# Two attention and two expert layers in one kernel: first 512 tokens routed inside the attention, zero stores issued later, last shared expert between the two sets, fetches spread over attention steps

**Profiler page.** One profiled execution on the slowest core, in us unless ns is written; L12 is line 12 of the kernel. 1 busy time (PEld: TensorE's weight loads), 2 busy tenths in 40 slices (PEclk: granted clock), 3 DMA queues, 4 the chain that ended last, 5 costly groups with the idle time before them and its releaser, 6 DMA issues.

```text
span 1132.1 us, 21349 instructions
## 1 busy us (share of the span) xinstructions
PE 922.3 (81%) x6648; PEld 710.7 (63%) x6648; DVE 738.2 (65%) x2735; ACT 534.3 (47%) x1567; POOL 448.6 (40%) x581
## 2 busy tenths in 40 slices
PE   0168879797778849879789989899878999999997
PEld 0035556565566737666457667577567887888886
DVE  1048888788654413525996795886975775857755
ACT  0087979696224313336545665665722323223221
POOL 1066969585734460005864463553555000000000
PEclk9988999897989869998979989999999999999999
DMA  9980000000021221110104000000000000000000
GB/s 344 404 344 1 7 6 27 6 2 1 2 75 36 61 73 50 45 39 19 41 8 189 11 1 1 11 2 1 1 1 1 1 10 1 1 10 1 10 1 10
DMA packets 36671, 52.58 MB, mean 46 GB/s; under 512 B 5073, under 2 KB 21969, under 8 KB 35793
## 3 DMA queue, kind: packets, MB, share of 16 engines
q1 hardware_dynamic: 23184, 23.95, 6.2%
q10 hardware_dynamic: 11328, 23.07, 5.2%
q0 software_dynamic: 2048, 4.20, 1.2%
HBM read 21.97 MB, written 29.23 MB: 45 GB/s over the span
## 4 chain that ended last, share of the span: by engine, by line
PE 61%; DVE 21%; issue 10%; POOL 3%; ACT 2%; DMA 1%; SPq 1%; DVEq 0%; POOLq 0%; ACTq 0%
PE bank L855 7%; PE bank L841 6%; PE bank L743 6%; PE bank L744 5%; PE bank L745 5%; DVE p L1499 5%; PE bank L1096 4%; PE bank L914 3%; PE bank L1009 3%; PE bank L1101 3%; PE bank L872 3%; PE bank L880 3%; PE bank L794 2%; POOL rows_in L662 2%; PE bank L990 2%
## 5 line engine op out<-in xcount | busy, mean ns | idle before, releaser
L593 POOL TENSOR_TENSOR p<-p,rden 128x512 f32<-128x512 f32 (+2 forms) x384 | 256.0, 689 | 167.0 <-DVE rden L1491 166.2
L1195 ACT ACTIVATE p<-p,nmax 128x256 f32<-128x256 f32 (+1 forms) x512 | 241.0, 478 | 78.2 <-DVE nmax L1499 78.2
L1499 DVE CUSTOM_DVE_ANT_0 p<-bank,mask 128x256 f32<-128x256 f32 (+1 forms) x512 | 174.4, 378 | 5.5 <-issue 5.5
L855 PE MATMUL bank<-ident,p 128*128 128x128 f32 x896 | 150.6, 300 | 6.6 <-issue 5.5
L1309 ACT ACTIVATE silu<-bank 128x512 f32<-128x512 f32 x108 | 64.4, 599 | 180.6 <-PE bank L745 178.9
L855 PEld LDWEIGHTS bank<-ident,p 128*128 128x128 f32 x896 | 110.6, 152 | 40.3 <-issue 22.7
L577 POOL TENSOR_TENSOR rstd<-vareps,minus_half 128x4 f32<-128x4 f32 x16 | 16.3, 1019 | 227.7 <-DVE vareps L1359 227.7
L1510 DVE COPY pt<-bank 128x512 f32<-128x512 f32 (+1 forms) x152 | 95.6, 629 | 10.8 <-PE bank L855 10.8
L1625 DVE SCALAR_TENSOR_TENSOR acc<-bank,combine,acc 128x128 f32<-128x128 f32 x256 | 72.0, 343 | 45.0 <-PE bank L1101 41.7
L1195 ACT ACTIVATION_READ_ACCUMULATOR p<-p,nmax 128x1 f32 x512 | 99.9, 195 | 0.0
L743 PE MATMUL bank<-x_high,wup_split 128*128 128x512 f32 x216 | 90.5, 419 | 9.6 <-DVE hidden L1827 8.6
(11 more groups left out here) (219 smaller groups left out, 1853.3 us busy)
## 6 DMA issues: line engine op xcount, KB each, us to landing
rows_in<-zeros ACTq DMA_DIRECT2D x1, 8192.0 KB, 52.5
rows_out<-zeros ACTq DMA_DIRECT2D x1, 8192.0 KB, 64.4
w<-in_w SPq DMA_DIRECT2D x2, 2304.0 KB, 17.5
rows_in<-zeros ACTq DMA_DIRECT2D x1, 3072.0 KB, 12.9
rows_out<-zeros ACTq DMA_DIRECT2D x1, 3072.0 KB, 22.6
x_tile<-rows_in SPq DMA_DIRECT2D x46, 64.0 KB, 1.8
rows_out<-y_tile SPq DMA_DIRECT2D x46, 64.0 KB, 1.6
ctxT<-in_ctxT SPq DMA_DIRECT2D x8, 256.0 KB, 4.6
```

What stands on the lines that cost most here:

```text
L593: ins = pool.tensor_tensor(pn, pn, inv, ALU.mult)
L855: ins = pe.transpose(out[:, col:col + P], att.p[:, n % att.pbuf, lo + kt * P:lo + (kt + 1) * P], ident[:, :])
L1195: act.activation(pn, pn, ACT.Exp, bias=nmax[:, n % ITEMS, qt:qt + 1], scale=-1.0, accum_out=den[:, n % ITEMS, qt:qt + 1]).then_inc(s.exped, 1)
L1499: ins = dve.tensor_tensor_reduce(att.p[:, n % att.pbuf, lo:lo + wd], src[:, lo:lo + wd], mask, -1.0, -2 * NEG, ALU.add, ALU.min, accum_out ...
```

**Timings so far.**

| what | us |
|---|---|
| time before, median of 3 runs | 1137.64 (1135.28 to 1139.8) |
| time of the profiled execution | 1133.95 |
| its span | 1132.1 |
| PE busy | 922.3 (81%) |
| DVE (VectorE) busy | 738.2 (65%) |
| ACT (ScalarE) busy | 534.3 (47%) |
| POOL (GpSimd) busy | 448.6 (40%) |
| HBM written | 29.23 MB |

**Computes.**

```python
def reference(x, ctx_1024, ...):
    # D=128, 16 heads (head width 8 in layer 0, 64 in layer 1), 2048 tokens
    x = x + tanh(g_xattn[0]) * attention0(layernorm(x), ctx, ctx, mask, ...)
    x = x + tanh(g_ffn[0]) * ffn0(layernorm(x), ...)
    x = x + tanh(g_xattn[1]) * attention1(layernorm(x), ctx, ctx, ..., lens)   # causal and padded keys
    x = x + tanh(g_ffn[1]) * ffn1(layernorm(x), ...)     # 16 experts, 4 chosen, and a shared one
    return x

def ffn0(h, ...):                      # E=8 experts, 2 chosen, hidden width 512
    shared = silu(h @ w1_shared) @ w2_shared
    p = softmax(h @ w_router)
    w, idx = top_k(p, 2);  w = w / w.sum(-1)
    routed = sum over e of cw[:, e] * (silu(h @ w1_routed[e]) @ w2_routed[e])   # cw: w where chosen, else 0
    return shared + routed
```

**Patch.**

- The four zero stores leave the start of ScalarE's program and are issued at step 8 of attention 0's first group; their source is half as wide (2 rows of 128, so 1 KB in place of 2 KB at a time).
- The first set's routing (logits, softmax, ranks, slots, table of tiles) moves from the expert stage to the steps 29 to 43 of attention 0's last group, with scratch buffers borrowed from experts 1. VectorE's wait for the constants stands before attention 0.
- In experts 0 ScalarE makes the high halves of the expert weights, which GpSimd had made; GpSimd makes the low halves, and scatters the first set after the fifth.
- The shared expert of the last group is computed between the two sets. The second set's positions are computed at tile 5 in place of tile 9, and its ranks are spread over three tiles in place of four.
- PE reads a tile's expert number into a register once, two tiles ahead, where it had read it twice, at its use.
- The fetches of groups 1 to 3 from `rows_out` go to chosen steps of the first two groups of attention 1, and so do the additions.

```diff
-TURN_B_SLOT, ADD0_SLOT, LN_SLOT = 9, 30, 38
-GATHER_STEP, ADD_STEPS = 1, {1: 11, 2: 19, 3: 29}
+TURN_B_SLOT, ADD0_SLOT, LN_SLOT = 5, 30, 38
+CLEAR_STEP = 8
+ROUTE0_LOGITS, ROUTE0_SHIFT, ROUTE0_EXP, ROUTE0_PARTS, ROUTE0_PLACES, ROUTE0_SLOTS = 29, 31, 33, [35, 36, 37], 39, [41, 43]
+GATHER_STEPS = {(0, 2 + 2 * j): 8 + j for j in range(8)} | {(0, 24 + 3 * j): 16 + j for j in range(8)} \
+    | {(1, 24 + 3 * j): 24 + j for j in range(8)}
+ADD_STEPS = {(0, 18): 1, (0, 48): 2, (1, 48): 3}
 
...
-    zeros = sb("zeros", [P, 4 * D])
+    zeros = sb("zeros", [P, 2 * D])
...
+    class Routing:
+
+
+        def __init__(self, i, logit, p, rank, chosen, slot, mask, top, above, equal, pick, over, done, done_n):
+            lo, hi = SETS0[i]
+            self.i, self.lo, self.hi, self.n = i, lo, hi, hi - lo
+            self.logit, self.p, self.rank, self.chosen, self.slot = logit, p, rank, chosen, slot
+            self.mask, self.top = mask, top
+            self.above, self.equal = (x[:, 0:self.n * E0 * E0].rearrange("p (r e f) -> p r e f", r=self.n, e=E0)
+                                      for x in (above, equal))
+            self.pick = pick[:, 0:2 * K0 * self.n * E0].rearrange("p (w k t e) -> p w k t e", w=2, k=K0, e=E0)
+            self.over = over[:, 0:E0 * self.n].rearrange("p (e t) -> p e t", e=E0)
+            self.done, self.done_n = (x[:, 0:SETTILES0[i] * E0].rearrange("p (t e) -> p t e", e=E0) for x in (done, done_n))
+
...
+    routing = [
+        Routing(0, score[:, :, 0:E0], prob[:, :, 0:E0], rank[:, :, 0:E0], combine_ahead[:, :, 0:E0], combine[:, :, 0:E0],
+                mask_a[:, :, :], top[:, :], above1, equal1, wide, wide[:, 2 * K0 * TILES * E0:],
+                wide[:, 2 * K0 * TILES * E0 + E0 * TILES:],
+                wide[:, 2 * K0 * TILES * E0 + E0 * TILES + SETTILES0[0] * E0:]),
+        Routing(1, logit0[:, lo_b:hi_b, :], prob0[:, lo_b:hi_b, :], rank0[:, lo_b:hi_b, :], chosen0[:, lo_b:hi_b, :],
+                slot0[:, lo_b:hi_b, :], mask_b[:, lo_b:hi_b, :], top0[:, lo_b:hi_b], above0, equal0, pick0, over0,
+                done0, done_n)]
...
         load_ctx(att1, 1, len(att1.units))
+        load_ctx(att1, 2, len(att1.units))
         sp.wait_ge(f0.tile_down, NTILES0)
         sp.wait_ge(f0.added, GROUPS)
         for dst, name in ((wgate[:, :, :], "wgate"), (wup[:, :, :], "wup"), (wdown[:, :, :, :], "wdown")):
             sp.dma_start(dst, a[name]).then_inc(w_ffn1_in, 16)
-        for it in range(2, GROUPS):
-            load_ctx(att1, it, len(att1.units))
+        load_ctx(att1, 3, len(att1.units))
...
-                if att is att1 and it == 0 and GATHER_STEP <= step < GATHER_STEP + (GROUPS - 1) * TILES * K0:
-                    gather(TILES * K0 + step - GATHER_STEP)
+                if att is att1 and (it, step) in GATHER_STEPS:
+                    gather(GATHER_STEPS[it, step])
...
-                if e == 5:
-                    pool.wait_ge(att0.s.pv, FIRST + GROUPS * att0.sets)
-                if e == 7:
-                    pool.wait_ge(att0.s.wo, FIRST + GROUPS)
-                split(sems["ffn0"], e, [(w1[:, e, :], w1_split[:, e, 0, :], w1_split[:, e, 1, :])])
-                if e == LN_SPLIT:
-                    ln(sems["ffn0"], 1)
-
+                pool.wait_ge(s.w_high, e + 1)
+                pool.tensor_tensor(w1_split[:, e, 1, :], w1[:, e, :], w1_split[:, e, 0, :].bitcast(F32), ALU.subtract)\
+                    .then_inc(s.w_split, 1)
+                if e == 4:
+                    pool.wait_ge(s.cleared, 64)
+                    pool.wait_ge(s.slots, 1)
+                    for n in range(TILES * K0):
+                        scatter(n)
+                        if n == 3:
+                            ln(s, 1)
             ln(s, 2)
             ln(s, 3)
-            pool.wait_ge(s.cleared, 64)
-            pool.wait_ge(s.slots, 1)
-            for n in range(TILES * K0):
-                scatter(n)
             pool.wait_ge(w_attn1_in, 16 * 4)
             for i in range(3):
...
+                if ahead is not None and ahead[0] is sems["ffn0"]:
+                    if step == ROUTE0_LOGITS:
+                        pe.wait_ge(w_ffn0_in, 48)
+                        router(ahead[0], 7, wr0[:, :], E0, 0)
+                    if step == ROUTE0_PLACES:
+                        positions(0, 6)
                 if step == ROUTE_LOGITS and ahead is not None and ahead[0] is sems["ffn1"]:
...
+            def expert_of(i):
+                return pe.value_load(tile_expert[0:1, i:i + 1], min_val=1, max_val=E0)
...
-                mine = bass.ds(pe.value_load(tile_expert[0:1, i:i + 1], min_val=1, max_val=E0), 1)
+                mine = bass.ds(expert[i], 1)
...
-            pe.wait_ge(w_ffn0_in, 48)
-            route(0)
...
-            positions(0, 3)
...
-            shared_up(3)
-            shared_down(3)
 
             pe.wait_ge(s.xnT_ready, 4)
             pe.wait_ge(s.w_split, 1 + E0)
             pe.wait_ge(s.table, 1)
-            pe.wait_ge(s.silu, GROUPS * C0)
-            pe.wait_ge(s.summed, GROUPS)
+            pe.wait_ge(s.silu, (GROUPS - 1) * C0)
+            pe.wait_ge(s.summed, GROUPS - 1)
+            expert = {}
             for first, end in ranges0:
                 turn_tile(first)
                 turn_tile(first + 1)
                 if first:
                     pe.wait_ge(s.table, 2)
+                    pe.wait_ge(s.silu, GROUPS * C0)
+                    pe.wait_ge(s.summed, GROUPS)
+                expert[first], expert[first + 1] = expert_of(first), expert_of(first + 1)
                 tile_up(first)
                 for i in range(first, end):
                     if i == TURN_B_SLOT:
...
                     turn_hidden(i)
                     if i > first:
                         tile_down(i - 1)
+                    if i + 2 < end:
+                        expert[i + 2] = expert_of(i + 2)
                 tile_down(end - 1)
+                if first == 0:
+                    pe.wait_ge(s.tile_silu, end)
+                    pe.wait_ge(s.tile_out, end)
+                    shared_up(3)
+                    shared_down(3)
 
...
+        def exps_of_router(i):
+            s, p = sems["ffn0"], routing[i].p
+            act.wait_ge(s.router_sub, i + 1)
+            act.activation(p, p, ACT.Exp).then_inc(s.router_act, 1)
...
+            def clear_rows():
+                act.wait_ge(cleared, 4)
+                for i, n in enumerate(ROWS0):
+                    for rows in (rows_in[i], rows_out[i]):
+                        act.dma_start(rows.rearrange("(p r w) d -> p r (w d)", p=P, w=2),
+                                      zeros[:, :].unsqueeze(1).to_broadcast([P, n // (2 * P), 2 * D]))\
+                           .then_inc(sems["ffn0"].cleared, 16)
+
             def step_of(it, step, items, ahead):
+                if att is att0 and it == 0 and step == CLEAR_STEP:
+                    clear_rows()
...
+                if step == ROUTE0_EXP and ahead is not None and ahead[0] is sems["ffn0"]:
+                    exps_of_router(0)
...
+            def high_weights(e):
+                if e == 5:
+                    act.wait_ge(att0.s.pv, FIRST + GROUPS * att0.sets)
+                if e == 7:
+                    act.wait_ge(att0.s.wo, FIRST + GROUPS)
+                act.activation(w1_split[:, e, 0, :], w1[:, e, :], ACT.Copy).then_inc(s.w_high, 1)
+
+            act.wait_ge(w_ffn0_in, 48)
+            act.wait_ge(att0.s.scores, FIRST + GROUPS * ITEMS)
+            for e in range(7):
+                high_weights(e)
             shared_silu(0)
+            high_weights(7)
+            high_weights(8)
             rows_out_of(1)
             shared_silu(1)
             rows_out_of(2)
             shared_silu(2)
             rows_out_of(3)
-            shared_silu(3)
-            exps(1)
+            exps_of_router(1)
             for first, end in ranges0:
                 high_part(first)
                 high_part(first + 1)
...
-        act.wait_ge(cleared, 4)
-        for i, n in enumerate(ROWS0):
-            for rows in (rows_in[i], rows_out[i]):
-                act.dma_start(rows.rearrange("(p r w) d -> p r (w d)", p=P, w=4),
-                              zeros[:, :].unsqueeze(1).to_broadcast([P, n // (4 * P), 4 * D]))                   .then_inc(sems["ffn0"].cleared, 16)
...
-                if att is att1 and it == 0:
-                    for g, at in ADD_STEPS.items():
-                        if at <= step < at + TILES:
-                            add_routed(g, [step - at])
+                if att is att1:
+                    for t in range(TILES):
+                        if (it, step - t) in ADD_STEPS:
+                            add_routed(ADD_STEPS[it, step - t], [t])
+                if ahead is not None and ahead[0] is f0:
+                    if step == ROUTE0_SHIFT:
+                        logits_out(0, 7)
+                        shifted(0)
+                    if step == ROUTE0_PARTS[0]:
```

(119 more changed lines are left out.)

126 lines of the change are left out of this document (42 added, 84 removed).

**Predicted.** The prediction named no single bound but three touched stretches: the start, the stage between the attentions, and the second attention's first group. It summed 0 - 14 - 10 - 5 - 5 = -34 us and forecast 1104 us, range 1082 to 1124.

**Effect.** Run time went down by 3.0%.

The changed kernel takes 1101.28 us (median of 4 runs, 1097.65 to 1106.68) against 1136.46 us for the kernel before on the same chips: ratio 0.9695, 95% interval 0.964 to 0.975. The prediction was 1104 us. The total was met, but several of its terms were not: they missed in opposite directions.

The account below looks back on a forecast made before the run.

Parts of the forecast that it names:

- the start is worth nothing: Start and attention 0: 44 us earlier constants, 50 us ScalarE block at step 8, 6 us given back, sum 0.
- routing in the attention's tail costs 4 us: End of attention 0: routing the first set there costs an estimated 4 us.
- the first set's tiles start 14 us earlier net: Stage between the attentions: routing moved and last shared expert (9 us) taken out; tiles start about 14 us earlier net.
- the second set starts another 10 us earlier: Between the tile sets: positions four slots earlier give 11 us, the shared expert fits in the gap, so 10 us.
- reading the expert's number ahead gives 5 us: Both tile sets: 5 us gained from PE's idle time, 10 us of it in 417 to 506, and the first set's.
- spreading the fetches gives 5 us: Second attention's first group: its first 82 us hold work that later takes 74; spreading the fetches gives 5 us.

**Why the total was right and several steps were wrong.**

Main cause. The change makes the kernel 35 us faster (1136.46 to 1101.28), and two parts carry most of it. The zero stores moved from the start into attention 0: with them alone put back as they were, the kernel took 1116.5 us, 15 us more. The expert's number is read once, two tiles ahead, in place of twice at its use: with this alone undone it took 1116.2 us, 15 us more in the medians and 9 in the profiled executions. A third part is smaller, the last shared expert between the two sets: undone, 1108.7 us, 7 us more. The part that the change is named after first, the routing of 512 tokens inside the attention, is worth nothing that can be measured: undone, 1100.1 us. These four differences of medians sum to 36 us, near the 35 of the whole, but that they need not add up is seen below, and one more gain stands in the traces: the gap between the two sets of tiles was 22.2 us before and is 14.4 us with the shared expert put ahead of both sets. The earlier slot of the second set's positions, its ranks over three tiles, the high halves of the weights on ScalarE and the spread fetches of attention 1 were not undone on their own.

A profiled execution by itself is only good to some 4 us a group: group 1 of attention 0, which no edit touches, took 54.2 us at a granted clock of 0.97 in the changed kernel and 58.1 us at 0.88 both with the routing put back and with the 2 KB stores put back.

Step "the start is worth nothing": wrong, a mis-sized term. The prediction reckoned 44 us of earlier start, a block of 50 us on ScalarE at step 8 and 6 us given back. The first scores did come 42.6 us earlier, and ScalarE was blocked at step 8, but without exponentials for only 32.5 us. The end of the first group came 14.0 us earlier, and this was kept through the next two; so 42.6 - 32.5 leaves 3.9 us as given back, a remainder and not a measurement. In the five kernels that issue the stores at step 8 the first group ended at 130.9 to 135.3 us, in the two with 2 KB stores at the start at 147.1 and 147.5. The error was to take the queue's content for a fixed number of packets, 6,000. When ScalarE was released at 68.3 us, the last store still had 28.0 us to run (47.47 + 48.8 = 96.3); at 387 GB/s that is 10.8 MB, or 10,600 packets of 1 KB. Before, 29.6 us at 410 GB/s were left, 12.1 MB in 2 KB packets. The rest of the sum was sound: 22,592 packets less 10,600, at 45.8 ns each (5.9% of 16 x 1097.3 us over 22,592) on 16 engines, is 34.3 us, and the four issues held the queue for 34.7 us.

Moving the stores paid because the queue holds the issuer for less time there. With the same 1 KB packets the four issues took 55.7 us at the start and 34.7 at step 8, and in both places 27.9 us of the last store were left at the release. What differs is the other traffic: at the start, 7.8 MB of inputs and weights shared the DMA engines.

Here the Trainium skill and the trace pull apart. The Trainium skill, "DMA: Bandwidth & Descriptors", section "Issuing engines are not separate DMA queues", calls the time that a sequencer spends on initiating a DMA usually small beside the DMA itself. Here the first of the four issues took 0.63 us, but the last took 34.75 us before and 20.85 us after, behind the packets of the others, and the measurement decides: a store of many thousand packets is charged to the engine that issues it. The same section says that the DMAs of all issuers interleave on the same engines, and with that this case agrees: one of SyncE's weight loads (`wo`) landed 15.9 us after its issue beside the stores and 5.8 us without them.

Step "routing in the attention's tail costs 4 us": wrong by a factor of three, and it was the largest error of mechanism. The last group went from 40.2 to 52.2 us, and back to 39.2 us with the routing taken out again. The prediction gave no reason for its 4 us, and two things were missing from it. First, the slots and the table stand in VectorE's program order ahead of the copy of the last context block, on which the output projection waits: PE stood 5.11 us there, and 0.93 and 1.72 us for copies delayed by the softmax and the ranks. Second, this block is 5.3 us of work when it runs in the expert stage (before the change, and with the routing put back), but took 9.2 us in the tail. The 3.8 us more fall between 285.25 and 291.50 us, beside GpSimd's five weight parts, which make low halves of the expert weights: there VectorE's two steps of 128x120 took 1.30 and 1.22 us, and 0.28 us each elsewhere. No run moved GpSimd's parts away with the routing left in place. Part of the 12 us goes with the clock: the group ran at a granted clock of 0.83 before and 0.78 after, and took 49.2 us at 0.90 in another kernel with the routing in it.

The Trainium skill, "SBUF — State Buffer", section "SBUF: two separate sides", states that VectorE and GpSimd share a pair of ports as an exclusive lock, held for a whole instruction, where VectorE's instruction has two inputs in SBUF and GpSimd's reads SBUF too, or where VectorE runs in a two-port mode. In the tail the trace agrees: five of VectorE's instructions with two inputs were stretched, each ends within 0.2 us of the end of one of GpSimd's parts, and the reductions between them, with one input, kept their 0.22 and 0.28 us.

Step "the first set's tiles start 14 us earlier net": wrong. They start 16.4 us earlier, but 14.0 of it is the start's, so this step gave 2. The stage itself became 14.3 us shorter, and 12.1 of it was paid in the tail. With the routing put back the stage is 10.3 us longer, and with the shared expert put back 9.4 us longer (346.3 - 298.3 against 38.6 us), near the 9 us that the prediction gave to the shared expert. The two exceed 14.3 because they are not independent: with the routing in the stage, taking the shared expert out of it brought only 4 us (52.8 to 48.9). What PE waits for in the stage now is the norm of the next group, handed from VectorE to GpSimd and back: three waits of 2.77, 2.95 and 2.56 us, 8.3 of its 12.2 idle us. VectorE's smallest step in it took 4.65 us while GpSimd ran its four last weight parts, from the timelines after:

```profile
307.04 4.65 DVE L1422 TENSOR_SCALAR vareps<-meanvar 128x4 f32<-128x4 f32 x1
```

```profile
306.67 4.99 POOL L716 TENSOR_TENSOR w_split<-w,w_split 128x512 fp32r<-128x512 f32 x4
```

At other times the same 128x4 step takes 0.17 us. Here it ends at 311.69 and GpSimd's block at 311.66: it waited for four instructions in a row, where in the tail VectorE got in after each. Yet it cost nothing: GpSimd's own part of that norm stands behind the four weight parts in its program order and began at 311.77.

Step "the second set starts another 10 us earlier": the number is right, 10.6 us, but partly by luck. The gap between the sets gave 6.4 of it (22.2 to 15.8 us); 4.2 came from the first set itself, which went from 42.5 to 38.3 us, and at least 2.3 of that is the expert's number read ahead (40.6 us with the reads put back), which the prediction had put into another term. With the shared expert put ahead again both sets start 10 us later, and the gap is 14.4 us in place of 15.8: as predicted, the gap takes the shared expert almost for free.

Step "reading the expert's number ahead gives 5 us": right in kind, too small. The distance between tiles fell from 2.57 to 2.23 us and rose to 2.60 with the reads put back, which made both sets together 10.4 us longer. The prediction took its 5 us from PE's idle time, 10 us in the second set. But the second read stood between the turning of one tile's hidden rows and the last product of the tile before, and most of its time was hidden in modelled busy time: for the same 501 products of the second set PE is busy 73.9 us in the changed kernel and 79.5 us with the reads put back, both at a granted clock of 0.96.

Step "spreading the fetches gives 5 us": too small for what it named, and then given back. The first group of attention 1 with its lead-in went from 124.8 to 115.2 us, and the second and third lost 2.0 and 7.9. The third waited for its context: the additions now end a group and a half later, the weights of experts 1 wait for them, and the last context was queued behind these 5.2 MB, so it landed 14.4 us after its issue. With the context ahead of the weights, it landed after 4.5 us, the group took 78.5 us in place of 84.6, and the kernel 1093.5 us. The prediction did not follow what the moved additions would release.

In sum the prediction had 0 + 14 + 10 + 5 + 5 = 34 us, and the marks give 14 + 2 + 11 + 10 - 0.5 - 1.4, or 35. That the total fits is luck: the start and the reads gave 19 us more than reckoned, and the routing in the tail and the late context took as much back.

**What to carry to other kernels.**

A large DMA is not free for the engine that issues it: look at the duration of the issue itself, and place it where little other traffic shares the DMA engines. Here it still stopped the softmax for 32.5 us; issuing it from an engine with nothing urgent to do was not tried. Work put into an engine's idle time can delay whatever stands behind it in program order, so look for what others wait for there, and time VectorE's small steps anew when they come to lie beside GpSimd's work. When a transfer waits on a semaphore that the change moves later, check everything that stands behind it in its queue.

**What was not expected of the hardware.**

- The queue did not hold a fixed number of packets: some 10,600 of 1 KB were left when the issuer was released, some 6,000 of 2 KB before. In bytes it was 10.8 and 12.1 MB, and the time left was the same at the start and at step 8 (27.9 us with 1 KB). What sets the limit stays open.
- Narrower packets held the issuer longer at the start, beside other loads: ScalarE was released at 58.6 us with 1 KB and at 52.1 us with 2 KB. Of these 6.5 us, 4.5 are the later end of the stores (86.5 against 81.9 us; 387 against 410 GB/s once the loads were through) and 2.0 the shorter time left at the release.
- Two register reads by PE at their use, against one two tiles ahead, cost 0.37 us a tile (2.60 against 2.23 us), more than PE's idle time showed.
- Steps of VectorE with two inputs took 1.2 to 1.3 us in place of 0.28 beside GpSimd's work on 128x512 tensors, and a 128x4 step with one input once took 4.65 us in place of 0.17.
